# Plain float32 operands on 64 partitions, even banks from the lower and odd banks from the upper row half, in place of high and low parts

## The diff under test

High and low parts are dropped. `feats` holds the features in plain float32 on all 128 partitions, both halves alike, and weights and query hold plain float32 too. A product is one float32 matmul of 64 rows: for an even bank it takes partitions 0 to 63 of both operands, for an odd bank partitions 64 to 127. The turned x lands in `feats` directly, and the VectorE and ScalarE instructions that made the parts go; in COSINE, VectorE now copies `feats` while ScalarE makes `scaled`.

```diff
-        feat_high = sb("feat_high", [P, N], F32R)
-        feat_low = sb("feat_low", [P, N], F32R)
-        query = sb("query", [P, 2, N], F32R)
+        feats = sb("feats", [P, N])
+        query = sb("query", [P, 2, N])
...
+        def row_half(b):
+            return slice(b % 2 * D, (b % 2 + 1) * D)
...
-            sp.dma_start(x_rows, x_turned).then_inc(turned_x_landed, 16)
+            sp.dma_start(feats[:], x_turned).then_inc(turned_x_landed, 16)
... prepare_tensor
-                pe.matmul(over, weights, feat_high[:, group_cols(g)], start=True, stop=False)
-                pe.matmul(over, weights, feat_low[:, group_cols(g)], start=False, stop=True).then_inc(prep_prods[layer], 1)
+                half = row_half(wide_bank_at(layer, g))
+                weights = mix_w[half, 0, :] if layer == ATTEND else wide[layer][half]
+                pe.matmul(over, weights, feats[half, group_cols(g)], start=True,
+                          stop=True).then_inc(prep_prods[layer], 1)
... prepare_scalar, COSINE: scaled only; the other layers: feats
-                act.activation(feat_high[:, group_cols(g)], features(layer, g), ACT.Copy).then_inc(prep_high[layer], 1)
+                    act.activation(feats[:, group_cols(g)], features(layer, g), ACT.Copy).then_inc(prep_held[layer], 1)
... prepare_vector
-                if layer == COSINE:
-                    dve.scalar_tensor_tensor(scaled[low_rows, group_cols(g)], ...)
-                dve.tensor_tensor(feat_low[:, group_cols(g)], features(layer, g), feat_high[:, group_cols(g)].bitcast(F32),
-                                  ALU.subtract).then_inc(prep_low[layer], 1)
+            if f == 1 and layer == COSINE:
+                dve.tensor_copy(feats[:, group_cols(g)], features(layer, g)).then_inc(prep_held[layer], 1)
... own_tensor
-                pe.matmul(own_place(layer, t), feat_high[:, cols], own_w[layer][:], start=True, stop=False)
-                mm = pe.matmul(own_place(layer, t), feat_low[:, cols], own_w[layer][:], start=False, stop=True)
+                mm = pe.matmul(own_place(layer, t), feats[half, t * P:(t + 1) * P], own_w[layer][half],
+                               start=True, stop=True)
... ATTEND: scores, next_query; split_query and rest_of_query go from VectorE
-                        pe.matmul(ps[:, cols], own, feat_high[:, cols], start=True, stop=False)
-                        mm = pe.matmul(ps[:, cols], own, feat_low[:, cols], start=False, stop=True)
+                        mm = pe.matmul(ps[:, cols], own[row_half(up)], feats[row_half(up), cols], start=True, stop=True)
...
-                pe.matmul(at, weights, feat_high[:, group_cols(m % G)], start=True, stop=False)
-                pe.matmul(at, weights, feat_low[:, group_cols(m % G)], start=False, stop=True).then_inc(q_made, 1)
+                half = row_half(r.at["query", m])
+                pe.matmul(at, mix_w[half, r.head(n) + 1, :], feats[half, group_cols(m % G)], start=True,
+                          stop=True).then_inc(q_made, 1)
... COSINE: scores
-                        for first, feats in ((True, feat_high), (False, feat_low)):
-                            pe.matmul(ps[:, at + up * BANK:at + (up + 1) * BANK], scaled[:, n * P:(n + 1) * P],
-                                      feats[:, cols], start=first, stop=False, skip_group_check=True)
+                        half = row_half(up)
+                        pe.matmul(ps[:, at + up * BANK:at + (up + 1) * BANK], scaled[half, n * P:(n + 1) * P],
+                                  feats[half, cols], start=True, stop=False, skip_group_check=True)
```

More of the change, by code:

```diff
@@ L6 @@
 F32 = mybir.dt.float32
-F32R = mybir.dt.float32r
 U8 = mybir.dt.uint8
@@ L115, in build @@
         bv_mean = sb("bv_mean", [P, D])
-        wide = [sb(f"wide{layer}", [P, P], F32R) for layer in range(2)]
-        own_w = [sb("own_w0", [P, D + 2], F32R), sb("own_w1", [P, D + 2], F32R), sb("own_w2", [P, HEADS], F32R)]
-        mix_w = sb("mix_w", [P, HEADS, P], F32R)
+        wide = [sb(f"wide{layer}", [P, P]) for layer in range(2)]
+        mix_w = sb("mix_w", [P, HEADS, P])
         query_bias = sb("query_bias", [P, HEADS])
@@ L130, in build @@
         ba_cols, cos_cols = kept_cols("ba"), kept_cols("cos")
+        own_w = [w0_sb[:, D:2 * D + 2], w1_sb[:, 0:D + 2], wv_sb[:, C:C + HEADS]]
         nodes = [node_bufs[:, layer % 2] for layer in range(4)]
         mask_f = mask[:, :, :].bitcast(FP8)
-        held = tmp_b[:, :, :].rearrange("p t d -> p (t d)")
+        held_rows = tmp_b[:, :, :].rearrange("p t d -> p (t d)")
         free_turned = turned[:, 0].rearrange("p a b -> p (a b)")
@@ L139, in build @@
         inverse = [folded_in[:, :], mixed[:, :, :].rearrange("p t d -> p (t d)")]
-        x_rows = probs_t[:, 2, 0:N]
         upper_sb = tmp_a[:, :, :].rearrange("p t d -> p (t d)")[0:D, 0:upper_width]
@@ L162, in group_cols @@
             return slice(g * BANK, (g + 1) * BANK)
-        low_rows = slice(D, P)
+        def row_half(b):
+            return slice(b % 2 * D, (b % 2 + 1) * D)
         wide_made = [bank(6)[:, 0:P], bank(7)[:, 0:P]]
@@ L172, in build @@
         evened = sem("evened")
-        halved = sem("halved")
-        low_made = sem("low_made")
+        wide_copied = sem("wide_copied")
         kept_landed = sem("kept_landed")
@@ L217, in begin_scalar @@
             act.wait_ge(computed, 1)
-            act.activation(wide[0][:], wide_made[0], ACT.Copy).then_inc(halved, 1)
+            act.activation(wide[0][:], wide_made[0], ACT.Copy).then_inc(wide_copied, 1)
             act.wait_ge(kept_landed, 16)
@@ L225, in begin_scalar @@
             act.wait_ge(computed, 3)
-            act.activation(wide[1][:], wide_made[1], ACT.Copy).then_inc(halved, 1)
+            act.activation(wide[1][:], wide_made[1], ACT.Copy).then_inc(wide_copied, 1)
             act.wait_ge(evened, 1)
-            act.activation(own_w[0][:], w0_sb[:, D:2 * D + 2], ACT.Copy).then_inc(halved, 1)
-            act.activation(own_w[1][:], w1_sb[:, 0:D + 2], ACT.Copy).then_inc(halved, 1)
             act.activation(line_bias[:, 2:3], line_bias[:, 1:2], ACT.Copy, scale=-SHRINK)
@@ L242, in begin_vector @@
             dve.tensor_tensor(centering[:], centering[:], ident[:], ALU.add).then_inc(centering_made, 1)
[L244 to L251, removed]
             dve.wait_ge(kept_landed, 16)
@@ L260, in build @@
         mix_made = sem("mix_made")
-        mix_even = sem("mix_even")
-        mix_high = sem("mix_high")
+        mix_copied = sem("mix_copied")
         def mix_weights_tensor(pe, h):
@@ L281, in mix_weights_scalar @@
             act.activation(wv_sb[:, C:C + HEADS], ps[:, BANK + 4:BANK + 8], ACT.Copy,
-                           scale=-GAT_SLOPE * scale).then_inc(mix_even, 1)
+                           scale=-GAT_SLOPE * scale)
             act.activation(head_const[:], ps[:, BANK + 8:BANK + 12], ACT.Copy, scale=-GAT_SLOPE * scale)
             act.activation(mix_w[:, :, :], bank(0).rearrange("p (h e) -> p h e", h=HEADS), ACT.Copy,
[L285 to L294, removed]
+                           scale=-SHRINK * scale).then_inc(mix_copied, 1)
         PREPARE_STEPS = 5
@@ L300, in build @@
         prep_feats = sems("prep_feats", 4)
-        prep_high = sems("prep_high", 4)
-        prep_low = sems("prep_low", 4)
+        prep_held = sems("prep_held", 4)
+        prep_scaled = sem("prep_scaled")
         prep_prods = sems("prep_prods", 4)
         prep_wide = sems("prep_wide", 4)
-        prep_rest = sems("prep_rest", 4)
+        prep_rest = sem("prep_rest")
         own_made = sems("own_made", 4)
@@ L317, in features, with wide_bank_at @@
         def features(layer, g):
-            if layer == NODES:
-                return x_rows[:, group_cols(g)]
             return bank((6, 7, 4, 5)[g] if layer == ATTEND else g)
         def wide_bank(layer, g):
-            return bank({NODES: 2 + g, ATTEND: g, COSINE: 4 + g}.get(layer, 4 + g % 2))
+            return bank(wide_bank_at(layer, g))
+        def wide_bank_at(layer, g):
+            return {NODES: 2 + g, ATTEND: g, COSINE: 4 + g}.get(layer, 4 + g % 2)
         def prepare_tensor(pe, layer, g, f):
@@ L333, in prepare_tensor @@
                     pe.wait_ge(row_sems[NODES].added, len(row_of[NODES].groups))
-                feats = features(layer, g)
+                turned_feats = features(layer, g)
                 for t in range(GROUP):
                     for hf in range(2):
-                        mm = pe.matmul(feats[hf * D:(hf + 1) * D, t * P:(t + 1) * P], nodes[layer][:, g * GROUP + t, :],
+                        mm = pe.matmul(turned_feats[hf * D:(hf + 1) * D, t * P:(t + 1) * P], nodes[layer][:, g * GROUP + t, :],
                                        ident[:], start=True, stop=True)
@@ L353, in prepare_tensor @@
                     return
-                pe.wait_ge(prep_high[layer], g + 1)
-                pe.wait_ge(prep_low[layer], g + 1)
                 if layer == NODES:
```

(109 more changed lines are left out.)

## The program it belongs to

```python
# 0 NODES: attention from two scalars per node, softmax over j
e = leaky_relu(src[:, :, None] + dst[:, None, :], 0.2)
h = elu(softmax(where(adj > 0, e, -inf)) @ (x @ W) + x @ W_res);  x = LN(x + LN(h))
# 1 LINE: the same form, softmax over the other axis
l = leaky_relu(f1[:, None, :] + f2[:, :, None], 0.01)
x = LN(x + elu(softmax(where(adj > 0, l, -inf), axis=1) @ (x @ W1 + b1)))
# 2 ATTEND: four heads of dot-product attention
s = leaky_relu(q @ k.T / 8, 0.2) + mask
x = LN(x + leaky_relu(mean_heads(softmax(s) @ v), 0.2))
# 3 COSINE: cosine similarity
c = beta * (x @ x.T) / (norm_i * norm_j + bias) + mask
x = LN(x + softmax(c, axis=1) @ x)
```

## Baseline

| what | before |
|---|---|
| time, median of 3 runs | 712.35 us (711.3 to 712.5) |
| the profiled execution's own time | 713.39 us |
| its span on the slowest core (core 2) | 711.6 us; the other cores 704.4 to 710.7 |
| PE busy | 642.3 us (90%), 4556 instructions |
| weight loads (PEld) busy | 461.9 us (65%) |
| VectorE busy | 565.5 us (79%), 1015 instructions |
| ScalarE busy | 577.8 us (81%), 627 instructions |
| chain that ended last, by engine | PE 56%, ACT 8%, DVE 7% |

### Profiler output for the unedited kernel

One profiled execution on the slowest core, in us unless ns is written; L12 is line 12 of the kernel. 1 busy time (PEld: TensorE's weight loads), 2 busy tenths in 40 slices (PEclk: granted clock), 3 DMA queues, 4 the chain that ended last, 5 costly groups with the idle time before them and its releaser, 6 DMA issues.

```text
span 711.6 us, 11536 instructions; the slowest of 8 cores (704.4 to 711.6 us)
## 1 busy us (share of the span) xinstructions
PE 642.3 (90%) x4556; PEld 461.9 (65%) x4556; DVE 565.5 (79%) x1015; ACT 577.8 (81%) x627; POOL 15.9 (2%) x29
## 2 busy tenths in 40 slices
PE   3788787878879999999999999999999997889995
PEld 2766565734358777777777777777777775645542
DVE  2797896689778887888788877887878886599994
ACT  3899984599759987887887878878878883899993
POOL 5100000000000000000000000000000001000000
PEclk9999998589999999999999999999999999789998
DMA  9995000000000000000000000000000000000001
GB/s 168 90 83 43 1 2 0 1 1 1 1 1 0 1 1 1 1 1 1 2 0 2 1 1 1 1 1 1 2 1 1 1 1 1 1 1 0 1 1 29
DMA packets 5141, 8.05 MB, mean 11 GB/s; under 512 B 2464, under 2 KB 2464, under 8 KB 4960
## 3 DMA queue, kind: packets, MB, share of 16 engines
q0 software_dynamic: 2304, 4.20, 7.4%
q1 hardware_dynamic: 2640, 2.66, 1.4%
q10 hardware_dynamic: 144, 0.46, 0.2%
HBM read 19.38 MB, written 0.52 MB: 28 GB/s over the span
## 4 chain that ended last, share of the span: by engine, by line
PE 56%; ACT 8%; DVE 7%; issue 2%; DVEq 0%
PE ps L857 17%; PE ps L840 17%; PE ps L820 8%; PE ps L821 8%; ACT probs L1214 3%; ACT probs L1217 2%; ACT probs_t L1221 2%; PE ps L870 2%; PE ps L1179 2%; DVE folded_in L1313 1%; DVE probs_t L1297 1%; DVE mixed L1313 1%; PE ps L337 1%; DVE probs L1021 1%; DVE feat_low L394 0%
## 5 line engine op out<-in xcount | busy, mean ns | idle before, releaser
L1032 DVE COPY turned<-ps 128x512 f32<-128x512 f32 x224 | 147.2, 687 | 60.4 <-PE ps L840 59.5
L857 PE MATMUL ps<-turned,node_bufs 128*64 128x256 f32 x1280 | 155.4, 385 | 6.2 <-ACT folded_in L953 6.2
L857 PEld LDWEIGHTS ps<-turned,node_bufs 128*64 128x64 f32 x1280 | 86.5, 136 | 54.6 <-issue 18.3
L820 PE MATMUL ps<-feat_high,query 128*128 128x512 f32 x256 | 107.0, 418 | 0.9 <-DVE query L452 0.3
L821 PE MATMUL ps<-feat_low,query 128*128 128x512 f32 x256 | 101.2, 395 | 0.0
L943 ACT ACTIVATE turned<-ps 128x512 f32<-128x512 f32 x96 | 56.0, 606 | 43.6 <-PE ps L840 43.6
L840 PE MATMUL ps<-ident,probs_t 128*128 128x128 f32 x688 | 90.1, 276 | 1.4 <-ACT probs_t L935 1.3
L840 PEld LDWEIGHTS ps<-ident,probs_t 128*128 128x128 f32 x688 | 76.4, 141 | 21.5 <-issue 8.8
L935 ACT ACTIVATE probs_t<-probs_t 128x2048 f32<-128x2048 f32 x43 | 86.4, 2010 | 0.9
L840 PE MATMUL ps<-ident,probs 128*128 128x128 f32 x592 | 79.9, 282 | 6.7 <-ACT probs L935 5.6
L840 PEld LDWEIGHTS ps<-ident,probs 128*128 128x128 f32 x592 | 67.8, 144 | 23.9 <-issue 10.4
(11 more groups left out here) (182 smaller groups left out, 919.8 us busy)
## 6 DMA issues: line engine op xcount, KB each, us to landing
mask<-in_adj POOLq DMA_DIRECT2D x16, 256.0 KB, 34.3
probs_t<-in_x_turned SPq DMA_DIRECT2D x1, 1024.0 KB, 12.3
node_bufs<-in_x SPq DMA_DIRECT2D x1, 512.0 KB, 16.9
out<-tmp_a SPq DMA_DIRECT2D x4, 128.0 KB, 2.0
kept_sb<-in_kept ACTq DMA_DIRECT2D x1, 454.0 KB, 4.3
tmp_a<-in_upper SPq DMA_DIRECT2D x1, 256.0 KB, 16.4
tmp_b<-in_lower SPq DMA_DIRECT2D x1, 161.0 KB, 5.0
tmp_b<-in_biases SPq DMA_DIRECT2D x1, 130.0 KB, 19.8
```

Source lines behind the costliest of these rows:

```text
L820: pe.matmul(ps[:, cols], own, feat_high[:, cols], start=True, stop=False)
L857: mm = pe.matmul(ps[half:half + D, O0:O0 + 2 * P], nodes[layer][:, j, :], turned[:, p % 2, j, :], start=(j < 2), stop=(j >= T - 2))
L1032: dve.tensor_copy(turned[:, p % 2, c * GROUP:(c + 1) * GROUP, n % 2 * P:(n % 2 + 1) * P], bank(r.at["turn", n, c]).rearrange("p (a b) -> p ...
```

## Expected

PE was taken to bound ATTEND, more than half of the span. Queries plus 5 us, layer starts minus 8 and own products minus 2 gave -5 us: 707 us forecast, range 697 to 728.

## Measured

Slower: a run takes 2.6% more time than it did.

The changed kernel takes 729.76 us (median of 4 runs, 729.6 to 731.86), the kernel before 712.03 us beside it (711.3 to 712.5): ratio 1.0257, interval 1.0236 to 1.0278, 17.7 us slower. The forecast was 707 us, with a range of 697 to 728. Some executions took some per cent longer, at a lower granted clock on the cores of one die (749 and 751 us with the scores alone changed); they are left out of all times here.

A forecast was written before the change was run, and what follows sets the result against it.

The forecast's parts named there:

- TensorE bounds ATTEND, so VectorE's savings there buy nothing: ATTEND, 64 steps: PE busy for all of a 110 us window, VectorE for 88, so dropping twelve query splits gains nothing.
- The two row halves overlap as column halves do, so a step's scores keep their cost: Scores in ATTEND and COSINE: four float32 matmuls, two side by side, stay at 1.86 us a step, against 1.85 before.
- the way to 830 us: ATTEND's scores: row halves do not overlap, a step costs 1.9 us more, 64 steps add 120 us; slower overall had 0.34.
- The score stage neither gains nor loses, and ATTEND loses only what the queries cost: Scores in ATTEND and COSINE stay at 1.86 us a step; the only loss counted is plus 5 us for queries.
- A query costs 0.47 us more, 5 us in all: ATTEND's twelve query matmuls, without a partner: two passes of 0.47 us, 0.93 against 0.46 us each, plus 5 us.
- 8 us from the layers' starts: Layer boundaries: 1.5 to 2 us saved at each of three, 3 us at the first layer, in all 8 us.
- 2 us from the own products: Own products: 64 passes at 0.38 us each become 64 cheaper loads of half the rows, perhaps 2 us less.

## Review

### Why the prediction was wrong

The main cause of the measured 17.7 us: the scores of ATTEND run on row halves of the array between turns (transposes by the identity) that fill it, and TensorE loads no weights ahead across that change of shape. A step of ATTEND is twelve turns, the scores, four turns and the product; it now has two changes of shape more and takes 5.84 us in place of 5.62, in some 60 of 64 steps. With the scores of ATTEND alone changed, the kernel took 13 to 14 us more (725.9 against 711.7). When the same instructions of the changed kernel were put in an order that adds one change of shape to a step, the step took 0.20 us more, with two added 0.40 us, with none added the same. The second cause is the query matmuls, which have no partner in the other row half: with them alone changed the kernel took 7.9 us more. Savings between the layers, 6 to 7 us, gave some of it back.

The Trainium skill, TensorEngine Tiling (Array Packing), Key Properties, says that changing the tiling mode drains TensorE. The trace agrees as far as it can show this: at both borders of the scores the weight loads stop, for 0.17 and 0.76 us, and the next one starts with its own matmul; the ends of matmuls are modelled in the trace.

Point by point:

- *TensorE bounds ATTEND, so VectorE's savings there buy nothing.* Right. In the window of 110 us PE stays at 110.0 us busy, VectorE falls from 88 to 80, and the time rises.
- *The two row halves overlap as column halves do, so a step's scores keep their cost.* Right: 1.92 us before and after, from the first score to the next turn. Two differences make up this equality: four pairs of passes of 0.43 us are 1.72 us, less than eight passes of 0.23 before (1.85), and 0.2 us is the change of shape behind them. On all 128 rows the same eight float32 passes took 3.44 us and the kernel 811 us, so the way to 830 us that was named as the danger was a real one, and did not happen.
- *The score stage neither gains nor loses, and ATTEND loses only what the queries cost.* This step failed. The scores were priced by COSINE's product on column halves, 1.86 us from its start to the next matmul; that holds the border behind and not the one ahead, which was put at nothing. From the twelve turns to the scores it is 1.46 us in place of 1.28, from the last four turns to the product 0.58 in place of 0.53; over 61 steps that is some 13 us, and with the scores alone changed ATTEND took 12.6 us more. Of the 0.18 us, 0.09 were also there with plain float32 scores on all 128 rows and no change of shape; the other 0.09 and the 0.05 were not. The trace of before had a sign of it: behind that very product of COSINE the next scores' weights were loaded only at the start of their matmul (641.26), after 0.81 us without a load.

```profile
641.26 0.19 PEld L1163 LDWEIGHTS ps<-feat_high,query 128*128 128x128 f32 x1 [0.81 <-issue]
```

- *A query costs 0.47 us more, 5 us in all.* Right in kind, too small (and 12 times 0.47 is 5.6): it adds 1.06 us to its step in place of 0.46, 0.6 us more, and 7.9 us in a kernel where only that was changed. Its two passes take 0.43 us each; the other 0.2 us is the change of shape between turns and query, again left out.
- *8 us from the layers' starts and 2 us from the own products.* Nearer 7 in all: ATTEND begins 3.1 us earlier on the mean of the cores, COSINE follows 3.0 us sooner on the last score of ATTEND, and COSINE takes 0.5 us less. Most of the 3.1 us comes from the first layer, whose last product starts at 108.0 us in place of 110.9 (109.9 to 110.1 in the other traces with the same first layer as before), 2 to 3 us where 3 were forecast. From LINE's last product to ATTEND's first score it took 14.86 us on seven cores before, and 13.55 on five cores after, 1.3 us less; on the other three it took 16.0 us, at a granted clock of 0.91 from 170 to 210 us where the five had 1.00, and before, the eighth took 16.6 at the same clock. Part of that gain went back: the second group's small product there now takes 1.06 us to the next matmul (206.50 to 207.56 us), where it took 0.66 (206.14 to 206.80). What the own products gave is not told apart; the 0.38 us a pass that they were priced by is a duration that overlaps the next pass (in the first layer 32 of them start 0.21 us apart).

So the sum, forecast as 5 - 8 - 2 = -5 us, is 20.4 - 6.6 = +13.8 us by the mean of the cores, which is what their spans show. The time follows the slowest core, and there 2 to 4 us more are left. In the profiled execution that core had a lower granted clock in the stretch of LINE (which lasts to about 195 us, not 180) than core 4, 0.72 against 0.88 of 2.4 GHz, the upper of its two levels (1.2 GHz is the lower), from 115 to 170 us; before, the slowest core had 0.78 there against 0.84 on core 4. The mean of the eight cores in that stretch is 0.79 after and 0.80 before. Whether the change spreads the clocks of the cores there was not tried, so this part stays open.

### What to carry to other kernels

When small matmuls are paired on halves of the array, price the step from start to start with its neighbours on both sides, not the matmuls alone: here the pairs cost exactly what they replaced, and the step still grew by 0.22 us; a change of shape more cost 0.20 us. Keep work of one array shape together as far as the banks allow, and look for the matmul that has no partner; alone on a half it cost as much time as a pair, 1.06 us with the change of shape. Instructions saved on engines that do not bound a stage return nothing there, and here the 3 us or less that they gave at a layer's border did not pay for the gaps in the stage between.

### What the runs showed of the hardware

- Weights were loaded ahead while the array kept its shape, and not across a change: with full-array float32 scores the following turn's load started 0.43 us before its matmul, with row-half scores at the same time as its matmul, after 0.76 us of idle. The Trainium skill, TensorE: Matmul & The Clock Gate, Part 3, says that a weight load overlaps matmuls in flight only when its row group differs. The traces show the other case as well: in the kernel before, the load of a turn on all 128 rows started at 351.15 us, when the last score pass on all 128 rows started, and 0.23 us before its own matmul.
- Two plain float32 matmuls of 64 rows and 512 columns on the two row halves ran as two passes of 0.43 us side by side: four such matmuls, eight instructions, took 1.92 us, and eight passes on the whole array 3.44 us.
- A burst of four passes on row halves took 1.06 us to the next turn and one of eight 1.92 us: 0.86 us for each further four, and 0.2 us that each burst pays once.
- One change of the array's shape more in a step of the same instructions cost 0.20 us (5.84 to 6.04), two 0.40 us (7.58 to 7.97), none nothing (6.90 and 6.90).
